# A fused transformer kernel on eight cores: steps of maxima placed anew, later load estimates, own feed-forward buffers, idle products and a halved last scaling

## What was changed

- The loads of the four lambda vectors and of ln_w and ln_b are put down as taking 9.0 us to land, not 2.6.
- Steps `c_two` stand in front of scores ("pre") or between the two value products ("mid"), no longer behind scores ("post"). Which of them ScalarE copies is a table: 6 or 7 of 10 in a pair of maps, not 5.
- The last scaling, of heads 6 and 7, is done in two steps: tiles 0 to 2 after passes 12 and 14, tiles 3 to 5 after passes 13 and 15. VectorE does each in three instructions. The first three turns wait for the former alone.
- Idle products: a new kind `plain` (identity by identity, 128 x 128), 12 of them in place of 6 `busy` ones of 512 columns at "turned", and 23 more in the local layers; "parted" has 14 for 8, "mapped" 5 for 20, and "normed" is 9 new ones.
- Feed-forward: the normed input is made in buffers of its own (`f_hx`), and its high and low parts (`f_hb`) have one place for each of the two blocks, so the second block's no longer wait for the first block's last products.

Only changed lines are shown; the same renaming in other functions is left out.

```diff
@@ -332,8 +332,8 @@
-    load("c_lams", sem="lams", count=4, after=[("dma", "row_in", 0), *values, *rotated])
-    load("c_lnwb", sem="lnwb", count=2, after=[("dma", "row_in", 0), *values, *rotated])
+    load("c_lams", sem="lams", count=4, after=[("dma", "row_in", 0), *values, *rotated], lasts=9.0)
+    load("c_lnwb", sem="lnwb", count=2, after=[("dma", "row_in", 0), *values, *rotated], lasts=9.0)
...
@@ -345,10 +345,15 @@
-    op("pe", "busy", "turned", after=[("pe", "c_x", 0, k) for k in range(2)] + [("pe", "b_down", 1, 5), ("pool", "w_lo", ("v",))], takes=[("busy", "turned")], frees=[("busy", "turned")], took=1.4)
-    P.idle["turned"] = 6
-    P.by_ref["pe", "c_rot", (0, 1, 0)]["after"].append(("pe", "busy", ("turned",)))
-    busy("parted", 8, rotated)
+    def plain(name, count, after, ahead=(), took=0.22):
+        op("pe", "plain", name, after=after + [("dma", "ident")], takes=[("plain", name)], frees=[("plain", name)], took=took * count)
+        P.idle[name] = count
+        for ref in ahead:
+            P.by_ref[ref]["after"].append(("pe", "plain", (name,)))
+    plain("turned", 12, [("pe", "c_x", 0, k) for k in range(2)] + [("pe", "b_down", 1, 5)])
+    P.by_ref["pe", "c_rot", (0, 1, 0)]["after"].append(("pe", "plain", ("turned",)))
+    busy("parted", 14, rotated)
...
@@ -356,7 +361,8 @@
-    busy("mapped", 20, [("pe", "c_ft", 15)])
+    busy("mapped", 5, [("pe", "c_ft", 15)])
+    busy("normed", 9, [("pe", "c_wo", t) for t in range(2)] + [("pe", "busy", "mapped")])
...
@@ -426,13 +432,13 @@
-    for u in range(4):
-        op("act", "c_n1", u, after=[("pool", "w_lo", ("o",))] + [("pool", "c_ft", t) for t in range(4 * u, 4 * u + 4)] + [("dve", "c_n2", u - 1)] * (u > 0))
-        op("dve", "c_n2", u, after=[("act", "c_n1", u)] + [(scaled_on(u - 2), "c_n3", u - 2)] * (u > 1))
-        op("pool", "c_n2", u, n=2, after=[("dve", "c_n2", u)])
-        op(scaled_on(u), "c_n3", u, n=5, after=[("pool", "c_n2", u), ("dve", "c_lam", 1)])
+    for u in range(5):
+        op("act", "c_n1", u, after=[("pool", "w_lo", ("o",))] + [("pool", "c_ft", t) for t in passes_of(u)] + [("dve", "c_n2", u - 1)] * (u > 0), took=0.5 if u < 3 else 0.35)
+        op("dve", "c_n2", u, after=[("act", "c_n1", u)] + [(scaled_on(u - 2), "c_n3", u - 2)] * (u > 1), took=0.55 if u < 3 else 0.35)
+        op("pool", "c_n2", u, n=2, after=[("dve", "c_n2", u)], took=2.5 if u < 3 else 1.5)
+        op(scaled_on(u), "c_n3", u, n=5 if u < 3 else 3, after=[("pool", "c_n2", u), ("dve", "c_lam", 1)], took=3.5 if u < 3 else 1.1)
-        op("pe", "c_ot", q, after=[(scaled_on(u), "c_n3", u) for u in range(4)], takes=[("c_ot", q)])
+        op("pe", "c_ot", q, after=[(scaled_on(u), "c_n3", u) for u in (0, 1, 2, 3 + q // 3)], takes=[("c_ot", q)])
...
@@ -544,8 +550,9 @@
-                op("dve", "f_x", *n, k, after=[("pe", "f_x", *n, k), ("dma", "d_const")] + ([(low_on(*before), "f_hl", *before, 4 + k)] if b else projected), frees=[("f_x", *n, k)], took=0.55 * part)
-                op("act", "f_x", *n, k, after=[("dve", "f_x", *n, k)] + ([("pe", "f_g", *before, 5), ("pe", "f_a", *before, 4)] if b else projected), took=0.55 * part)
+                op("dve", "f_x", *n, k, after=[("pe", "f_x", *n, k), ("dma", "d_const")] + ([("dve", "f_xl", *before, k), ("act", "f_x", *before, k)] if b else projected), frees=[("f_x", *n, k)], took=0.55 * part)
+                used = [("pe", "d_qk", g, 1) for g, (ll, w) in enumerate(WINDOWS) if ll == l] + [("pe", "d_v", g) for g, (ll, w) in enumerate(WINDOWS) if ll == l]
+                op("act", "f_x", *n, k, after=[("dve", "f_x", *n, k)] + projected * (b == 0) + used * (fb == 1) + [("pe", "f_g", l - 1, fb, 5), ("pe", "f_a", l - 1, fb, 4)] * (l > 0), took=0.55 * part)
...
@@ -567,8 +574,8 @@
-                held = ("dve", "f_xl", *n, j) if j < 2 else (low_on(*n), "f_hl", *n, j - 2)
-                op("dve", "f_mul", *n, j, after=[("act", "f_ge", *n, j), ("pe", both, *n, j), held], frees=[(both, *n, j)], took=0.15 + 0.45 * part)
+                held = [(low_on(*n), "f_hl", *n, j - 2)] if j > 1 else [(low_on(*before), "f_hl", *before, j + 4)] if b else projected
+                op("dve", "f_mul", *n, j, after=[("act", "f_ge", *n, j), ("pe", both, *n, j)] + held, frees=[(both, *n, j)], took=0.15 + 0.45 * part)
...
@@ -586,6 +593,11 @@
+    plain("lifted", 7, [("pe", "d_x", 0, 0, k) for k in range(2)])
+    plain("first_turn", 3, [("pe", "d_turn", 1, 1)], [("pe", "d_sim", (1, 0))])
+    plain("first_sim", 5, [("pe", "d_sim", 1, 1)], [("pe", "d_flip", (1, 0, 0))])
+    plain("first_flip", 4, [("pe", "d_flip", 1, 0, 1)])
+    plain("last_down", 4, [("pe", "f_down", 1, 1, 3)], [("pe", "f_down", (1, 1, 4))])
...
@@ -600,10 +612,7 @@
-    if pair % 2:
-        spots = [("post", 0), ("pre", 1), ("pre", 2), ("mid", 2), ("post", 3), ("post", 4), ("pre", 5), ("pre", 6), ("mid", 6), ("post", 7)]
-    else:
-        spots = [("post", 0), ("pre", 1), ("mid", 1), ("post", 2), ("pre", 3), ("pre", 4), ("mid", 4), ("post", 5), ("pre", 6), ("pre", 7), ("mid", 7)]
+    spots = sorted([("pre", s) for s in range(8)] + [("mid", s) for s in ((1, 5) if pair % 2 else (1, 3, 6))], key=lambda v: (v[1], v[0] == "mid"))
...
@@ -622,10 +631,11 @@
-    return m > 0 and h == 1 and (m > 2 or 2 * qt + h >= LED)
-SHARED = [(m, qt, 1) for m in range(2, 16, 2) for qt in range(OWN) if shared(m, qt, 1)]
+    k = 2 * qt + h
+    return m > 0 and (k in ((1, 2, 4, 6, 7, 9) if m % 4 else (0, 1, 3, 4, 6, 7, 8)) if m > 2 else h == 1 and k >= LED)
+SHARED = [(m, qt, h) for m in range(2, 16, 2) for qt in range(OWN) for h in range(2) if shared(m, qt, h)]
...
@@ -661,7 +671,17 @@
-    return "dve" if u == 3 else "pool"
+    return "dve" if u > 2 else "pool"
+def passes_of(u):
+    return range(4 * u, 4 * u + 4) if u < 3 else range(9 + u, 16, 2)
+def tiles_of(u):
+    return slice(0, 6) if u < 3 else slice(3 * (u - 3), 3 * (u - 3) + 3)
...
@@ -820,7 +840,8 @@
-        f_hb, f_ge, d_ot = z.take("f_hb", 2, 2, 384, dt=F32R), z.take("f_ge", 384), z.take("d_ot", 2, 512, dt=F32R)
+        f_h0, f_ge, d_ot = z.take("f_hb", 2, 2, 384, dt=F32R), z.take("f_ge", 384), z.take("d_ot", 2, 512, dt=F32R)
+        f_hx = [z.take(f"f_hx{i}", 384) for i in range(2)]
...
@@ -832,6 +853,7 @@
+        f_hb = [f_h0, d_xb[:, :, :, 385:769]]
...
@@ -1196,12 +1218,19 @@
-                any_w = "v" if name == "turned" else "o"
-                w.wait_ge(*lo_of((any_w,)))
+                w.wait_ge(*lo_of(("o",)))
-                    ins = e.matmul(bank_of("busy", name), w3[any_w][:, 0, 0, 0:128], w3[any_w][:, 0], start=True, stop=True, skip_group_check=True)
+                    ins = e.matmul(bank_of("busy", name), w3["o"][:, 0, 0, 0:128], w3["o"][:, 0], start=True, stop=True, skip_group_check=True)
+                ins.then_inc(PE, 1)
+            def plain(name):
+                w.wait_ge(*dma("ident"))
+                for s in freed("plain", name):
+                    w.wait_ge(*s)
+                for _ in range(P.idle[name]):
+                    ins = e.matmul(bank_of("plain", name)[:, 0:128], ident[:, :], ident[:, :], start=True, stop=True, skip_group_check=True)
...
@@ -1584,9 +1613,10 @@
-                for t in range(4 * u, 4 * u + 4):
+                for t in passes_of(u):
-                e.activation(c_sq, c_oo[:, :, 64 * u:64 * u + 64], ACT.Square).then_inc(SC, 1)
+                heads = slice(64 * min(u, 3), 64 * min(u, 3) + 64)
+                e.activation(c_sq[:, tiles_of(u)], c_oo[:, tiles_of(u), heads], ACT.Square).then_inc(SC, 1)
...
@@ -1656,10 +1686,16 @@
-                w.wait_ge(*pe("f_g", *part_before(l, fb), 5))
-                w.wait_ge(*pe("f_a", *part_before(l, fb), 4))
+                w.wait_ge(*pe("f_g", l - 1, fb, 5))
+                w.wait_ge(*pe("f_a", l - 1, fb, 4))
+                if fb:
+                    for g, (layer, win) in enumerate(WINDOWS):
+                        if layer == l:
+                            w.wait_ge(*pe("d_qk", g, 1))
+                            w.wait_ge(*pe("d_qk", g, 0))
+                            w.wait_ge(*pe("d_v", g))
-                e.activation(f_hb[:, 0, k, 0:n], f_hf[k][:, 0:n], ACT.Copy).then_inc(SC, 1)
+                e.activation(f_hb[fb][:, 0, k, 0:n], f_hx[k][:, 0:n], ACT.Copy).then_inc(SC, 1)
...
@@ -1941,11 +1980,9 @@
-                e.tensor_tensor(o4[:, 0:3], o4[:, 0:3], wb, ALU.mult).then_inc(VE, 1)
-                e.tensor_tensor(o4[:, 3:6], o4[:, 3:6], wb, ALU.mult).then_inc(VE, 1)
-                w.wait_ge(*dve("c_n3", u, part=3))
-                e.tensor_tensor(o4[:, 0:3], o4[:, 0:3], bb, ALU.add).then_inc(VE, 1)
-                e.tensor_tensor(o4[:, 3:6], o4[:, 3:6], bb, ALU.add).then_inc(VE, 1)
+                e.tensor_tensor(o4, o4, wb, ALU.mult).then_inc(VE, 1)
+                w.wait_ge(*dve("c_n3", u, part=2))
+                e.tensor_tensor(o4, o4, bb, ALU.add).then_inc(VE, 1)
...
@@ -2067,19 +2104,21 @@
-                w.wait_ge(*low(*part_before(l, fb), 4 + k))
```

(32 more changed lines are left out.)

## The program it belongs to

```python
x = _layernorm(x + linear_attention(x, Wq, Wk, Wv, Wo))
x = _layernorm(x + (silu(x @ wg.T) * (x @ wu.T)) @ wd.T)
# second attention: 8 heads of two maps each, d = 16, q and k rotated (rotary), softmax over the 1,024 keys of a sequence
o1 = softmax(q1 @ k1.T * d ** -0.25) @ v
o2 = softmax(q2 @ k2.T * d ** -0.25) @ v
o = o1 - lam * o2                     # lam from four small vectors
ms = mean(square(o), axis=-1)
o = (o * rsqrt(ms + 1e-8) * ln_w + ln_b) * (1 - LAMBDA_INIT)
x = _layernorm(x + o.reshape(b, s, e) @ Wo.T)
# two local layers
for l in range(2):
    x = x + local_attention(rotary(l2norm(q)), rotary(l2norm(k)), v) @ wo
    h = layernorm(shift_token(x)) * lg + lb
    a, g = split(h @ w1 + b1)
    x = x + (a * gelu(g)) @ w2 + b2
x = _layernorm(x)
```

## The kernel as it stood

| what | before |
|---|---|
| two timed runs | 604.62 and 631.57 us, median 618.09 us |
| profiled execution, its time / its span | 602.89 / 601.1 us |
| spans of the 8 cores | 587.7 to 601.1 us |
| mean granted TensorE clock of the cores | 0.960 to 0.979 |
| PE (matmul) busy | 543.9 us, 90% |
| PEld (weight load) busy | 394.9 us, 66% |
| DVE (VectorE) busy | 402.6 us, 67% |
| ACT (ScalarE) busy | 307.9 us, 51% |
| POOL (GpSimd) busy | 241.2 us, 40% |
| chain that ended last | PE 69%, DVE 12%, POOL 5%, ACT 5%, DMA 3% |

### Profiler output for the unedited kernel

One profiled execution on the slowest core, in us unless ns is written; L12 is line 12 of the kernel. 1 busy time (PEld: TensorE's weight loads), 2 busy tenths in 40 slices (PEclk: granted clock), 3 DMA queues, 4 the chain that ended last, 5 costly groups with the idle time before them and its releaser, 6 DMA issues.

```text
span 601.1 us, 10682 instructions; the slowest of 8 cores (587.7 to 601.1 us)
## 1 busy us (share of the span) xinstructions
PE 543.9 (90%) x4030; PEld 394.9 (66%) x4030; DVE 402.6 (67%) x923; ACT 307.9 (51%) x654; POOL 241.2 (40%) x303
## 2 busy tenths in 40 slices
PE   4999899989896999999999979799997989999994
PEld 3777778877553344444444467587796967878884
DVE  3688972347874577787773168769856595796664
ACT  3323333223304477777777513666973549579431
POOL 2567663425203210306564046338432390741211
PEclk9999999998879699999999999899998999999997
DMA  6411022002212121101230010002111210000000
GB/s 175 127 43 45 22 69 79 2 1 37 83 46 66 37 71 45 43 31 48 62 89 19 1 46 0 2 2 59 57 41 52 61 41 10 7 10 6 10 19 26
DMA packets 19903, 25.39 MB, mean 42 GB/s; under 512 B 5498, under 2 KB 13868, under 8 KB 19852
## 3 DMA queue, kind: packets, MB, share of 16 engines
q1 hardware_dynamic: 19852, 24.71, 14.3%
HBM read 17.67 MB, written 0.66 MB: 30 GB/s over the span
## 4 chain that ended last, share of the span: by engine, by line
PE 69%; DVE 12%; POOL 5%; ACT 5%; DMA 3%; issue 2%; SPq 2%; POOLq 0%; DVEq 0%; ACTq 0%
PE pw L195 20%; PE ps L1287 11%; PE ps L195 6%; PE pw L962 5%; PE pw L1220 5%; PE pw L1264 4%; PE ps L962 3%; PE ps L1204 2%; DVE c_mx L1875 2%; PE pw L1161 2%; PE pw L1410 2%; PE pw L1370 2%; DMA x<-in_L_attn_x 1%; ACT d_sm L1637 1%; POOL stat L2145 1%
## 5 line engine op out<-in xcount | busy, mean ns | idle before, releaser
L1568 ACT ACTIVATE c_p<-pw 128x644 f32<-128x644 f32 x128 | 83.3, 705 | 24.8 <-PE pw L1264 24.7
L1287 PE MATMUL ps<-c_p,c_v 128*64 128x322 f32 x512 | 89.0, 459 | 0.0
L1875 DVE TENSOR_REDUCE c_mx<-pw 128x2 f32<-128x1024 f32 x47 | 56.8, 1221 | 12.3 <-PE pw L1220 11.7
L1287 PEld LDWEIGHTS ps<-c_p,c_v 128*64 128x64 f32 x512 | 30.3, 138 | 31.8 <-issue 19.1
L1220 PE MATMUL pw<-c_kst,c_qst 48*128 48x512 f32 x160 | 38.8, 492 | 8.9 <-DVE c_mx L1872 4.1
L2256 POOL TENSOR_TENSOR d_ss<-d_ss,half 128x16 f32<-128x16 f32 (+1 forms) x11 | 32.0, 2913 | 35.9 <-DVE d_ss L1993 35.9
L195 PE MATMUL pw<-f_hb,d_w 128*124 128x384 f32 (+3 forms) x216 | 38.6, 325 | 2.8 <-DVE f_hb L2078 2.8
L1637 ACT ACTIVATE d_sm<-d_sm,d_mx 128x256 f32<-128x256 f32 x80 | 39.6, 506 | 0.0
L1220 PEld LDWEIGHTS pw<-c_kst,c_qst 48*128 48x128 f32 x160 | 15.6, 193 | 34.4 <-DVE c_mx L1875 12.1
L195 PE MATMUL pw<-wqkv,d_xb 128*128 128x512 f32 x144 | 36.8, 401 | 0.0
L195 PEld LDWEIGHTS pw<-f_hb,d_w 128*124 128x124 f32 (+1 forms) x216 | 34.4, 194 | 3.4 <-DVE f_hb L2078 3.1
(11 more groups left out here) (341 smaller groups left out, 1362.8 us busy)
## 6 DMA issues: line engine op xcount, KB each, us to landing
staging<-in_L_ffn_wqkv SPq DMA_DIRECT2D x12, 256.0 KB
c_kst<-k_parts SPq DMA_DIRECT2D x14, 192.0 KB
staging<-in_L_ffn_w SPq DMA_DIRECT2D x10, 248.0 KB
c_qst<-q_parts SPq DMA_DIRECT2D x14, 120.8 KB
xpos<-in_c_xpos SPq DMA_DIRECT2D x2, 768.0 KB, 5.8
staging<-in_L_ffn_w SPq DMA_DIRECT2D x10, 124.0 KB
x<-in_L_attn_x SPq DMA_DIRECT2D x2, 512.0 KB, 7.1
staging<-in_L_ffn_wo SPq DMA_DIRECT2D x4, 256.0 KB
```

Source lines behind the costliest of these rows:

```text
L1287: ins = e.matmul(pv[64 * k:64 * k + 64, 0:NH], c_v[:, kt, 33 * hd:33 * hd + 64], p[:, NH * k:NH * k + NH], start=kt == 0, stop=kt == 7, sk ...
L1568: e.activation(c_p[q % 4].rearrange("p (i n) -> p i n", i=2), pw[b0 // 2 - 1][:, :].rearrange("p (i n) -> p i n", i=2)[:, :, 0:NH], ACT.Ex ...
L1875: e.tensor_reduce(c_mx[:, m // 2 % 2, :, qt, h], both, AX.X, ALU.max).then_inc(VE, 1)
```

## Forecast, written ahead of the run

The prediction took TensorE to bound the kernel where the change acts; its terms 8 + 1.5 + 2.5 + 1.5 - 1.2 = 12.3 us, taken from 603.5 us, gave 591 us, with a range of 583 to 601 us.

## Measured

New time over old: 0.9779, so faster.

The kernel after the change takes 589.90 us (median of 11 runs), the kernel before, on the same chips, 603.56 us (median of 10). The ratio is 0.9779, 95% interval 0.9750 to 0.9808, that is 13.3 us less, or 2.2%, and the interval just reaches across 2%.

A forecast was written before the change was run, and what follows sets the result against it.

The forecast's parts named there:

- Where the kernel is bound: Middle of the second attention: TensorE sets the time, busy for 58.74 of 60 us at full clock.
- the one at 190 us: Second attention: VectorE stops 4.53 us on ln_b's load, TensorE 4.09 us behind it; 2.8 + 2.3 us of clock lost.
- The loads: Second attention: planning loads at 9.0 removes the stop and most of the clock's fall, 4.1 + 4 = 8 us saved.
- strongest counter-case: Clock falls elsewhere once TensorE no longer rests at 190 us, and added products delay the local layers: about 603 us.
- The order of the maxima: Second attention: new order and more ScalarE copies return only part of 1.3 us idle; 1.5 us saved over the stage.
- The last scaling: End of the attention: half the columns, three instructions instead of five, and shorter square and sum save 2.5 us.
- The shorter chain: End of the attention: power of 12 columns (2.28 us) and scaling (about 2 us) shrink by about 1.1 + 1 us.
- Buffers and idle products: Local layers: own buffers and idle products save 1.5 us of clock lost around 460 us; 23 added products cost 1.2 us.
- 2.2 us of lost clock: Local layers around 460 us: clock at 0.56 over 5 us, of which buffers and idle products may save 1.5 us.
- Their price: Local layers: 23 further small products at 0.11 us each are 2.5 us, half in idle time, so 1.2 us lost.

## Looking back

### Why the prediction was right in sum and wrong in its terms

The forecast was 591 us with a range of 583 to 601 us; 589.9 us were measured, and the direction was right. The terms were not: they erred both ways and made up for each other, so that the total came so near is luck. Each measured value below is what the kernel after loses (or gains) with that part alone put back, from four executions, good to 3 or 4 us.

**The main cause.** TensorE spent 24.7 us less at half clock (1.2 GHz): 32.4 us per core before, 7.7 us after, as a mean of eight cores. At one half of a us per us, as the cores of either kernel differ (0.49 and 0.51), that is 12.4 us of the 13.1 us by which the mean span fell. With the idle products of before alone, 17.0 us of half clock and 6.6 us of time came back; with the loads, the feed-forward buffers or the last scaling of before, 8.5 us of half clock each. The shorter waits that the last three also brought were spent again on the fifth part: the new order of the maxima costs 7.9 us, and with it put back the kernel took 581.1 us.

**Where the kernel is bound** was right: on TensorE, through all of the second attention. But the sum took most of the clock's loss to be an effect of one stop, the one at 190 us.

**The loads (forecast 8 us, measured 3.6 us).** The step was that VectorE's stop on ln_b goes and most of the clock lost at 190 to 210 us comes back. The mechanism is shown: with the loads planned at 2.6 us again, VectorE stops for 4.1 us (core 7), the clock is 0.50 from 190 to 200 us there and falls on all eight cores, and the kernel takes 593.0 us. The size was too large for two reasons. It was read from the slowest core, on which TensorE stopped for 4.1 us; on the other seven it was 0.8 to 3.3 us, 2.1 us in the mean of all, and three cores had no fall of the clock there at all. And after the change a different wait, for the rows of maxima (0 to 4.2 us, 2.0 us in the mean), stands in nearly the same place, and on four cores the clock falls at about 200 us. That is in part what the forecast named as its strongest counter-case, that the clock falls elsewhere. With the loads as before, the stop swallows this wait: it costs 1.0 us beside the clock.

**The order of the maxima (forecast 1.5 us saved, measured 7.9 us lost): the step that failed.** It held that the change can only return part of TensorE's 1.3 us of rest in 60 us. A stage that rests so little can lose far more than it can win, and the forecast counted no loss. The new places and copies took the stretch from first to last scores from 149.1 us to 156.5 us. About 4.4 us of that are short waits all along it: 2.5 us in six turns for ScalarE's copies of rows, 1.3 us and 0.9 us for maxima of VectorE. About 3.0 us are a queue and the clock that falls behind it: on one core the rows of maxima are ready at 192.2 us but leave at 198.35 us, behind other loads in SyncE's queue, and TensorE waits 4.2 us for them (2.0 us in the mean of eight cores). The split comes from the kernel with the idle products of before, whose order has the rows ahead of the key and query loads: none of its cores waits for them and the stretch is 153.5 us. With only the table of ScalarE's copies put back the kernel took 588.3 us, so most of the loss is the places. The forecast had not looked at which steps share a queue or a bank with those that moved.

**The last scaling (forecast 2.5 us, measured 5.8 us).** The shorter chain was right but smaller than forecast: 1.33 us for the power instead of 2.28 us, and 1.1 us for the scaling on VectorE instead of 1.9 us, together 1.7 us for the 2.1 us that were counted. Not counted was that the first tiles' turns and projections now fill TensorE's rest. With the scaling whole again, and the 5 idle products that the change leaves there, TensorE rests for 6.06 us and runs at half clock for 6.8 us on all cores; beside the 20 products of before the rest was 1.5 us, so part of the 5.8 us hangs on their number.

**Buffers and idle products (forecast 1.5 us saved less 1.2 us, measured 5.9 us and 6.6 us).** The buffers were taken for a small part of 2.2 us of lost clock. With one shared buffer again the second block waits 1.9 and 1.5 us (core 4), but other waits shrink; in the mean of all cores it is 2.1 us of waits and 8.5 us more at half clock, so clock is the larger half of their worth. The idle products were only looked at in the local layers, as a cost. Their main effect is ahead of the scores: there, on core 4, the clock was 0.50 and 0.87 in the two stretches of 10 us from 160 to 180 us in the kernel before, three cores spent 13.7 us at half clock, and the forecast had no term for it. With the idle products of before, these 13.7 us came back on four cores, and the stretch to the first scores was 182.9 us for 177.0 us. Their price was also misread: the forecast took 0.11 us from ten turns of 128 x 128, which are one record each, but a product of two 128 x 128 float32 tiles stands as two records in the trace (24 records, 2.84 us, for 12 products), so one costs 0.24 us and not 0.11 us. They cost next to nothing all the same: the mean span less half of its half clock is 579.2 us with and without them.

What stays open: how the parts depend on each other. Each was put back alone, and the planner ordered all steps anew each time; the five costs sum to 14.0 us against 13.3 us, but each has an interval of 3 to 4 us, and the sum one of some 10 us. At least the last scaling and the idle products share a rest, and the place of the rows in SyncE's queue changed with the idle products. Open is also why cores that run the same program lose the clock at different places.

### What to carry to other kernels

Where TensorE sets the time and its clock has two levels, add up the time at half clock over all cores first: half of it is a first estimate of what the clock costs (12.4 of 13.1 us here), and what stands ahead of each fall shows which rest to fill, be it with a step that is ready or with idle products that depend on nothing late. A change in the order of a stage that is already full has little to win; before making it, check which other steps share its banks, its copies and the in-order DMA queue of what the stage waits for: here short waits for maxima and copies cost about 4.4 us and the queue, with its fall of the clock, about 3.0 us. And when several changes come together, put each back alone: here four were good for 22 us by their single costs, and one took back 8. And read a wait on all cores before it is priced: on one core the queue looked like 4.2 us, and it was 2.0 us in the mean.

### What the runs showed of the hardware

- A full row of busy TensorE says nothing of its clock: from 160 to 170 us before, core 4 was busy for 9.88 of 10 us at a granted clock of 0.50. What preceded was a looser stretch (8.20 of 10 us busy). The Trainium skill, page "TensorE: Matmul & The Clock Gate", section "What's actually happening", says that "the default state is throttled, and activity releases the throttle"; here products that nobody reads kept the clock up (7.7 us at half clock per core with them, 24.7 us without); but a busy row alone did not release it in these 10 us.
- Cores that run the same program differ: half clock was 17 to 41 us per core before, 0 to 14 us after, which goes with the spread of spans (13.4 us before, 7.8 us after) and gives the slowest core the larger gain (14.6 us, the fastest 9.0 us).
- GpSimd's power takes 1.33 us for 6 columns and 2.28 us for 12, so about 0.16 us per column on top of 0.4 us: half the columns save less than half the time.
- Stops of like length cost unlike time: with the loads planned at 2.6 us, TensorE stopped for 3.1 to 3.7 us on all eight cores, and half clock behind it lasted 3.4 us on three of them and 10.2 to 20.5 us on the other five.
